# Later next-stage load, reordered first masked unit, and all partial-sum and output stores on SyncE

**Profile.** One profiled execution on the slowest core, in us unless ns is written; L12 is line 12 of the kernel. 1 busy time (PEld: TensorE's weight loads), 2 busy tenths in 40 slices (PEclk: granted clock), 3 DMA queues, 4 the chain that ended last, 5 costly groups with the idle time before them and its releaser, 6 DMA issues.

```text
span 3658.0 us, 47192 instructions; the slowest of 8 cores (3644.4 to 3658.0 us)
## 1 busy us (share of the span) xinstructions
PE 3569.5 (98%) x16651; PEld 1631.4 (45%) x16651; DVE 1796.2 (49%) x2127; ACT 499.6 (14%) x754; POOL 355.3 (10%) x629
## 2 busy tenths in 40 slices
PE   5999999999999999999999999999999999979999
PEld 3444444444444444444444444444444444434444
DVE  6554445444454445444443443333444444447776
ACT  6111111111111111111111101110000022200000
POOL 4000000000000000000000000010000001000000
PEclk7999999999999999999999999999999999999999
DMA  8767777777767767769556677669988987788885
GB/s 232 136 141 150 145 140 141 141 135 142 138 143 150 144 138 142 139 137 210 93 99 104 142 167 148 136 137 222 183 182 181 215 182 157 166 210 190 200 193 149
DMA packets 171110, 575.88 MB, mean 157 GB/s; under 512 B 17792, under 2 KB 39936, under 8 KB 165888
## 3 DMA queue, kind: packets, MB, share of 16 engines
q0 software_dynamic: 86400, 304.13, 51.3%
q1 hardware_dynamic: 43344, 187.46, 17.6%
q10 hardware_dynamic: 41136, 81.28, 6.1%
HBM read 785.13 MB, written 91.75 MB: 240 GB/s over the span
## 4 chain that ended last, share of the span: by engine, by line
PE 93%; DMA 5%; DVE 1%; issue 1%; ACT 1%; SPq 0%; POOL 0%; ACTq 0%; DVEq 0%; POOLq 0%
PE bk L475 92%; DMA pt<-ptd 1%; DMA H<-hcd 1%; DMA xs<-x 1%; DMA xt<-xT 1%; DMA gTd<-gb 1%; DMA ptd<-ot 1%; ACT xn L522 0%; ACT X L531 0%; DVE bst L653 0%; DVE Sh L714 0%; DVE X L751 0%; PE bk L406 0%; PE bk L488 0%; ACT m L558 0%
## 5 line engine op out<-in xcount | busy, mean ns | idle before, releaser
L475 PE MATMUL bk<-X,Sh 128*128 128x512 f16 x5504 | 1221.7, 379 | 1.7 <-ACT m L558 1.7
L475 PE MATMUL bk<-X,raw 128*128 128x512 f16 x4976 | 1115.4, 381 | 24.2 <-ACT m L558 13.6
L475 PEld LDWEIGHTS bk<-X,Sh 128*128 128x128 f16 x5504 | 538.3, 98 | 642.3 <-issue 2.7
L475 PEld LDWEIGHTS bk<-X,raw 128*128 128x128 bf16 x4976 | 488.6, 98 | 617.6 <-issue 36.5
L714 DVE TENSOR_TENSOR Sh<-raw,raw 128x2048 f16<-128x2048 bf16 (+2 forms) x262 | 310.2, 1184 | 591.8 <-PE bk L475 571.1
L558 ACT ACTIVATE m<-bk 128x512 f32<-128x512 f32 x445 | 264.5, 597 | 2277.1 <-PE bk L475 1887.5
L475 PE MATMUL bk<-H,Sh 128*128 128x512 bf16 x2580 | 571.5, 379 | 0.0
L475 PE MATMUL bk<-H,raw 128*128 128x512 bf16 x2279 | 513.7, 383 | 14.2 <-ACT m L558 10.8
L475 PEld LDWEIGHTS bk<-H,Sh 128*128 128x128 f16 x2580 | 252.5, 98 | 304.6 <-issue 0.4
L475 PEld LDWEIGHTS bk<-H,raw 128*128 128x128 bf16 x2279 | 224.3, 99 | 289.0 <-issue 25.1
L809 DVE TENSOR_TENSOR m<-m,m 128x512 f32<-128x512 f32 x145 | 100.4, 693 | 443.8 <-ACT m L558 443.8
(11 more groups left out here) (72 smaller groups left out, 1123.8 us busy)
## 6 DMA issues: line engine op xcount, KB each, us to landing
raw<-hwg POOLq DMA_DIRECT2D x172, 512.0 KB, 10.2
raw<-hwu POOLq DMA_DIRECT2D x172, 512.0 KB, 9.5
mk<-mask SPq DMA_DIRECT2D x128, 512.0 KB, 8.7
raw<-hwd POOLq DMA_DIRECT2D x128, 448.0 KB, 9.8
ptd<-ot ACTq DMA_DIRECT2D x64, 512.0 KB, 8.4
pt<-ptd SPq DMA_DIRECT2D x64, 512.0 KB, 9.4
raw<-hwt POOLq DMA_DIRECT2D x64, 512.0 KB, 11.4
raw<-hwd POOLq DMA_DIRECT2D x64, 480.0 KB, 12.5
```

Of the source, the lines that this page charges most:

```text
L475: ins = te.matmul(bank(n, s)[:, :], A[:, k * 128:(k + 1) * 128], B[:, k * 512:(k + 1) * 512], start=(k == 0 and i in first), stop=(k == nk ...
```

**Old kernel.**

- time before, median of 3 runs: 3659.85 us (3658.38 to 4140.59)
- profiled execution: its own time, span of the slowest core: 3659.59 us, 3658.0 us
- spans of the 8 cores: 3644.4 to 3658.0 us
- TensorE busy: 3569.5 us (98%), 16651 matmuls
- VectorE busy: 1796.2 us (49%)
- ScalarE busy: 499.6 us (14%)
- GpSimd busy: 355.3 us (10%)
- chain that ended last: TensorE 93%, DMA 5%, VectorE 1%, ScalarE 1%
- TensorE's longest waits at the products: ScalarE's copies of banks (m): 26.2 us in 6 waits; mask of weights (raw): 7.4 us; H load: 3.4 us; X load: 3.2 us

**Task.**

```python
xn = layernorm(x)                                   # x: 4 x 2048 x 4096, f32
s  = einsum('bsk,nk->bsn', xn, weight * elem_mask)  # mask in 32 x 32 blocks, 4096 x 4096
g  = einsum('th,ih->ti', xn, w_gate) * s_gate       # 11008 x 4096, int32 weights
u  = einsum('th,ih->ti', xn, w_up) * s_up
h  = silu(g) * u
f  = einsum('ti,hi->th', h, w_down) * s_down        # 4096 x 11008
x  = x + s * silu(f)
```

**Modification.** The load of the next stage's first B block (B11) is asked for at the sixth unit of a pass, not right behind its second. SyncE issues the stores of the partial sums and of the outputs, in line with its loads, where ScalarE did. In the first masked unit (UC) the banks of two quarters are copied to ot without g and xT, the combinations follow, and the four multiplications by g and additions of xT (fin) come last. The mask is loaded in two parts, the first ahead of the B loads, the second behind the first xT load. Besides, the last product of the last unit is split in two halves with their own finish, product (1, 0) runs ahead of the last transposes, and a ScalarE copy for the unit after a wide one is moved before the stores.

```diff
@@ values
-V11 = [UD <= n < UC and not A11[n] for n in range(NU)]
+V11 = [UD <= n <= UC and not A11[n] for n in range(NU)]
@@ sync
+                def pstore(n, h):
+                    if h == 0:
+                        if A11[n]:
+                            sy.wait_ge(a11, A11C[n])
+                        else:
+                            sy.wait_ge(v11, V11C[n])
+                        sy.wait_ge(c22, n + 1)
+                    else:
+                        sy.wait_ge(c12, n + 1)
+                        sy.wait_ge(c21, n + 1)
+                    sy.dma_start(qh(d_pt[(n - UD) % 16], h), qh(ot, h)).then_inc(o_st[h], 16)
...
                     if s >= 2:
-                        for h in range(2):
-                            pload(first, h)
-                        for h in range(2):
-                            pload(first + 1, h)
-
-                    sy.wait_ge(prod, PC[first - 1, 6])
-                    if s == 1:
-                        sy.wait_ge(hc_st, 16 * (KOF[1] + KCH[1]))
-                    if s == 3:
-                        sy.wait_ge(xc_st, 64)
-                        sy.dma_start(me0[:, :], d_me[:, 0:256]).then_inc(me0_ld, 16)
-                    bload(s + 1, 0)
-                    if s >= 2:
-                        for v in range(2, 16):
-                            for h in range(2):
-                                pload(first + v, h)
-
+                        pload(first, 0)
+                        pstore(first - 1, 0)
+                        pstore(first - 1, 1)
+                        pload(first, 1)
+                    for v in range(15):
+                        n = first + v
+                        if s >= 2:
+                            pload(n + 1, 0)
+                        if s < 3:
+                            for h in (1, 0) if wide(n) else (0, 1):
+                                pstore(n, h)
+                        if s >= 2:
+                            pload(n + 1, 1)
+                        if v == 5:
+                            sy.wait_ge(prod, PC[first + 4, 0])
+                            if s == 1:
+                                sy.wait_ge(hc_st, 16 * (KOF[1] + KCH[1]))
+                            if s == 3:
+                                sy.wait_ge(xc_st, 64)
+                                sy.dma_start(me0[:, :], d_me[:, 0:256]).then_inc(me0_ld, 16)
+                            bload(s + 1, 0)
+
+                sy.wait_ge(prod, PC[UC - 1, 0])
+                sy.dma_start(me[:, 256:1024], d_me[:, 256:1024]).then_inc(me_ld[0], 16)
                 for i in range(1, 4):
                     sy.wait_ge(prod, PC[UC - 1, i])
                     bload(4, i)
-                sy.dma_start(me[:, :], d_me).then_inc(me_ld, 16)
...
                             sy.wait_ge(fmul, w)
                             sy.wait_ge(fadd, w)
+                            sy.dma_start(qh(d_out[v - 1], h), qh(ot, h)).then_inc(o_st[h], 16)
                         sy.dma_start(qh(gb, h), qh(d_g[v], h)).then_inc(g_ld[h], 16)
                         sy.dma_start(qh(xt, h), qh(d_xT[v], h)).then_inc(xt_ld[h], 16)
+                    if v == 0:
+                        sy.dma_start(me[:, 1024:], d_me[:, 1024:]).then_inc(me_ld[1], 16)
...
@@ tensor
-                    if kd == "c" and (s == 0 or s == 1 and wide(n)):
-                        te.wait_ge(fmul, 4 * (n - UC) + s + 1)
+                    if kd == "c" and s == 0 and not wide(n):
+                        te.wait_ge(fmul, 4 * (n - UC) + 1)
...
+                    if (n, i) == (NU - 1, 6):
+                        for hh in range(2):
+                            if hh:
+                                te.wait_ge(c12, n)
+                            for k in range(nk):
+                                ins = te.matmul(bank(n, 3 + hh)[:, 0:256], A[:, k * 128:(k + 1) * 128],
+                                                B[:, k * 512 + hh * 256:k * 512 + hh * 256 + 256], ...)
+                            ins.then_inc(tl_p, 1)
+                        return
...
                 product(0, 0)
+                product(1, 0)
                 transposes(7)
@@ scalar
-                    if n >= 2:
+                    if n >= 2 and not (wide(n - 1) and n < UC):
                         mcopy(n, 0)
...
                     if not wd:
                         mcopy(n, 2)
+                    elif n < UC:
+                        mcopy(n + 1, 0)
...
-                    if kd == "d" and ps < 2:
-                        for h in (1, 0) if wd else (0, 1):
...
-                            sc.dma_start(qh(d_pt[v], h), qh(ot, h)).then_inc(o_st[h], 16)
...
-                    if kd == "c":
-                        w = n - UC
-                        for h in (1, 0) if wd else (0, 1):
-                            sc.wait_ge(fadd, 4 * w + ((4, 3)[h] if wd else 2 * h + 2))
-                            sc.dma_start(qh(d_out[w], h), qh(ot, h)).then_inc(o_st[h], 16)
@@ vector
+                def direct(n):
+                    ps = npass(n)
+                    for i, k, s, sm, h in ((Q11, 2, 0, v11, 0), (Q21, 3, 1, c21, 1)):
+                        after(n, k)
+                        otfree(n, i)
+                        if ps <= 0:
+                            ve.tensor_copy(q(ot, i), bank(n, s)[:, :]).then_inc(sm, 1)
+                        else:
+                            ve.wait_ge(pt_ld[h], 16 * (n - UD - 15))
+                            ve.tensor_tensor(q(ot, i), bank(n, s)[:, :], q(pt, i), ALU.add).then_inc(sm, 1)
...
+                def widec(n):
+                    nx = LOADS[n + 1]
+                    maskw(n + 1, nx[0])
+                    maskw(n + 1, nx[1])
+                    ssum(n + 1, 0)
+                    maskw(n + 1, nx[2])
+                    ssum(n + 1, 1)
+                    direct(n)
+                    combo(4, 0)
+                    ssum(n + 1, 2)
+                    ve.wait_ge(cp, CC[n, 1])
+                    wide12(n)
+                    combo(4, 1)
+                    wide22(n)
+                    maskw(n + 1, nx[3])
+                    ssum(n + 1, 3)
+                    combo(4, 2)
+                    ve.wait_ge(v11, V11C[n])
+                    fin(n, q(ot, Q11), Q11, 0)
+                    ve.wait_ge(c21, n + 1)
+                    fin(n, q(ot, Q21), Q21, 1)
+                    ve.wait_ge(c12, n + 1)
+                    fin(n, m6[:, :], Q12, 2)
+                    ve.wait_ge(c22, n + 1)
+                    fin(n, m8[:, :], Q22, 3)
```

More of the change, by code:

```diff
@@ L163, in build_nc @@
                                             sem("mcp"), sem("e32_ld"))
-        xc_st, me_st, me0_ld, me_ld, wm = (sem("xc_st"), sem("me_st"), sem("me0_ld"),
-                                                sem("me_ld"), sem("wm"))
+        xc_st, me_st, me0_ld, wm = sem("xc_st"), sem("me_st"), sem("me0_ld"), sem("wm")
+        me_ld = sems("me_ld", 2)
         b_ld = sems("b_ld", 5)
@@ L170, in build_nc @@
         p1, p2, p3, gsl, fmul, fadd = sem("p1"), sem("p2"), sem("p3"), sem("gsl"), sem("fmul"), sem("fadd")
+        tl_p, tl_m, tl_a = sem("tl_p"), sem("tl_m"), sem("tl_a")
         base = (nc.sbuf_base + 63) // 64 * 64
@@ L334, in _ @@
                     bload(4, i)
-                sy.dma_start(me[:, :], d_me).then_inc(me_ld, 16)
                 for v in range(16):
-                    n = UC + v
                     for h in range(2):
@@ L343, in _ @@
                         else:
-                            w = 4 * v - 4 + (4 if wide(n - 1) else 2 * h + 2)
+                            w = 4 * v - 4 + (4 if wide(UC + v - 1) else 2 * h + 2)
                             sy.wait_ge(fmul, w)
                             sy.wait_ge(fadd, w)
+                            sy.dma_start(qh(d_out[v - 1], h), qh(ot, h)).then_inc(o_st[h], 16)
                         sy.dma_start(qh(gb, h), qh(d_g[v], h)).then_inc(g_ld[h], 16)
                         sy.dma_start(qh(xt, h), qh(d_xT[v], h)).then_inc(xt_ld[h], 16)
-                for h in range(2):
-                    sy.wait_ge(o_st[h], 16 * 48)
+                    if v == 0:
+                        sy.dma_start(me[:, 1024:], d_me[:, 1024:]).then_inc(me_ld[1], 16)
+                sy.wait_ge(fadd, 62)
+                sy.dma_start(qh(d_out[15], 0), qh(ot, 0)).then_inc(o_st[0], 16)
+                sy.wait_ge(fadd, 63)
+                sy.dma_start(q(d_out[15], Q12), q(ot, Q12)).then_inc(o_st[1], 16)
+                for hh in range(2):
+                    cols = slice(1536 + 256 * hh, 1792 + 256 * hh)
+                    sy.wait_ge(tl_a, hh + 1)
+                    sy.dma_start(d_out[15][:, cols], ot[:, cols]).then_inc(o_st[1], 16)
+                sy.wait_ge(o_st[0], 16 * 48)
+                sy.wait_ge(o_st[1], 16 * 50)
             @blk.gpsimd
@@ L429, in released @@
                     else:
-                        te.wait_ge(c21, n + 1 if n < UC else n)
+                        te.wait_ge(c21, n + 1)
                 def product(n, i):
@@ L473, in product @@
```

(92 more changed lines are left out.)

**Effect.** Run time went down by 0.8%.

The changed kernel took 3631.69 us, the median of four runs, where the kernel before took 3659.85 us; the ratio is 0.992, with a 95% interval of 0.9891 to 0.9949. The predicted time was 3631 us.

What follows compares the result with a forecast made beforehand. TensorE was taken to bound the kernel, with gaps only at changes of stage. Second pass 6, masked stage 16, clock 5 and start and end 2 sum to 29 us won, so 3631 us, range 3614 to 3655.

Steps and rivals of the forecast that it cites:

- 2 for start and end: At the kernel's start and the split last product: about 2 us more won.
- 6 us of the 14.2: Second and third down passes: of TensorE's 14.2 us idle time, 6 us saved by a shorter store; the rest stays with B loads.
- keep 8 of the 24.2 us and win 16: Masked stage: of TensorE's 24.2 us idle time, 8 us stay because m6's copy still waits for g; 16 us are won.
- the mask behind xT for 8 us: Masked stage: moving 1.6 MB of mask behind the xT load moves about 8 us at 189 GB/s.
- About 5 us: Granted clock, 0.98 on average in both stage-change stretches against 1.00 in quiet ones: about 5 us recoverable, an estimate.
- The way to a slower time: Partial-sum stores and loads in one queue delay each other: 1 us lost in each of 16 units, 3676 us; slower by over 2% 0.02.

**Why the prediction was right or wrong.**

The main cause: the change gains where the stage changes, by taking waits of TensorE away at two places. At the start of the masked product idle time fell from 22.4 to 11.8 us (median of the cores) and the granted clock rose from 0.927 to 0.974; at the start of the second down pass idle time fell from 7.6 to 2.6 us. Undoing parts one by one on top of each other gave, in ratios to the kernel before: whole change 0.992; the first masked unit's order put back 0.9935; its mask as one load too 0.9952; stores by ScalarE too 0.9959; the next stage's first B load (B11) early too 0.9998. So the later B11 is worth about 0.4% when ScalarE issues the stores, and that step is clear of the intervals. The three parts that act on the masked unit give about 0.4% together; their two intervals, 0.9891 to 0.9949 and 0.9941 to 0.9977, overlap a little, but the idle time there does not leave it open: 11.8 us with them, 22.5 us without.

- **The predicted time was met (3631 us, measured 3631.69), but by luck in part: errors cancel.** The direction was right, and the interval of the ratio, 0.9891 to 0.9949, lies clear of 1. The sum was 6 us for the second pass, 16 for the masked stage, 5 for the clock and 2 for start and end. Read in the traces it is about 4, 10, 8 and at most 3 us, together some 25 us, where the spans of the two slowest cores differ by 25.9 us.
- **Second pass: the mechanism was right, "6 us of the 14.2" somewhat too much.** The step took the store's 19.31 us in the chain for a result of B11 loading beside it, and put the store at its median of 8.4 us afterwards. In the window that it read, 2520 to 2960 us, idle time fell by 3.8 us (14.2 to 10.4); at the second pass alone by 5.0 us, and at the third, which begins with 6.5 us where it was 6.1, by nothing. The mechanism was shown: with order, mask and stores as before, asking for B11 early took one core's idle time from 3.8 to 9.6 us and the store in the chains from 13.55 to 15.52 us (or none) to 20.82 to 22.99 us. So the store became shorter, but did not come down to its median. The rest stayed with the load of partial sums behind the three B loads, as foreseen: 31.66 us after.
- **Masked stage: the step that failed is "keep 8 of the 24.2 us and win 16".** It was too large by some 6 us: in its own window, on the slowest cores, 14.3 us stayed and 9.9 us were won (10.6 us at the stage's start, median of the cores). Before, TensorE's 24.2 us were 3.21 us for a B load, 7.39 us for masked weights and 13.64 us for a copy that waited for VectorE's work on the first unit. After, they were 5.72 us for B loads, none for masked weights and 8.58 us for a copy. The step kept one wait of 8 us, for a copy; it put the B loads at nothing. It also named three causes side by side: two banks copied out early, combinations ahead, and the mask behind xT for 8 us. The runs showed that these replace each other. With the order alone put back idle time was 11.8 us, with the mask's second part alone put ahead of xT 9.7 us, against 11.8 us with both in; only both put back brought 18.2 us. With the new order a late xT no longer holds up the mask of the second unit, and with the mask behind xT, xT is not late; one is enough. With both put back TensorE waited 6.5 to 9.3 us for a mask that VectorE could apply only after xT.
- **What stayed was put in the wrong place.** The step kept its 8 us for ScalarE's copy into the buffer m6, which waits until VectorE has multiplied by the first unit's g. After the change that g and xT had landed when VectorE came to them on the slowest core, and no core's VectorE waited for them longer than 1.01 us at a time. The long wait, 8.58 us, is near the 8 us by chance. It came a unit later: VectorE finishes the first unit last, its single g and xT buffers come free at 3269 us, and the second unit's xT load, asked for at 3270 us, takes 15.41 us.
- **The stores' part was missed.** The prediction priced SyncE's stores only as a risk. In the masked stage ScalarE's store made its next copy wait for the finished first unit: with order and mask as before, idle time was 18.2 us with SyncE storing and 22.5 us with ScalarE storing. With the new order this part is hidden too: with the stores alone put back it was 10.6 us.
- **The clock was undersized.** "About 5 us" became about 8, by estimate: 6 us in the masked stage and 2.4 us at the second pass (busy time by difference in clock). This made up for half of what the masked term had too much. The start showed 2.3 us less idle time, but the kernels with the new start lie between 40.8 and 42.8 us and one with the old start at 42.2 us, so it is not clear of the spread.
- **The way to a slower time did not come.** Loads and stores of partial sums in one queue were feared to delay each other. The loads' median, 9.4 us on the slowest core before and 12.0 us on the slowest after (8.0 to 9.4 and 8.3 to 12.0 us over the cores), rose a little, and TensorE did not idle within the second pass before or after (0.0 us between 2600 and 2840 us).

What ScalarE's earlier copy, the early product and the split last product give each was not tried. With these three alone left in, the ratio was 0.9998 with an interval of 0.9984 to 1.0012. In that run the second pass began with 8.8 to 13.6 us of idle time, above the 4.8 to 8.2 us of the kernel before; whether one of the three costs something there while B11 is early is open, and so is how much of B11's 0.4% belongs to that.

**What to carry to other kernels.**

When several edits relieve one wait, their prices need not add: work out which release comes last with all of them in, and expect the next one there; here it was the same wait one unit on, and the loads ahead of it. Before calling a part useless because putting it back alone costs nothing, put back its substitutes with it. A large prefetch asked for early was paid here by the small transfers beside it that stood in the chain; ask for it when nothing waits for a small one.

**What the runs showed of the hardware.**

A 0.5 MB load of partial sums took 31.66 us, and up to 42 us before, right behind three B loads of 1.9 MB, where its median is 9.4 us; and a 0.5 MB store from another engine's queue took 21.41 us beside a 1.8 MB load, where the median on that core was 8.1 us. A second queue was thus no way around a large transfer here. The Trainium skill, "Trainium Kernel Development and Optimization", section Key Constraints, says that transfers issued by SyncE, ScalarE and GpSimd run on the same 16 DMA engines and interleave, and that issuing from several only saves issue time. The runs agree in that the stores' queue alone changed nothing (0.9913 beside 0.992). They add that the issuing engine sets which transfer starts first: with B11 early, SyncE's program asked for it 2 us after the stores (core 0; median idle time 5.1 us at the second pass); with ScalarE storing and the masked unit's parts put back as well, B11 was asked for 5 us ahead of them (11.9 us).

Idle time at a stage change cost more than its length here. In the kernel before, right behind the wait of 13.64 us, TensorE went on at the lower of its two levels, 1.2 GHz (0.50; 2.4 GHz is 1.00): seven matmuls took 3.15 us, where 32 take 7.07 us at 1.00. The window 3297 to 3300 us of its slowest core:

```profile
3297.00:3300.00 3.00, 2.59 (x7) 0.94 (x8) 2.83 (x4) 1.25 (x3) 0.00 (x0) 0.50 0.54 158
```

With 10.6 us less idle time in the masked stretch the granted clock's mean rose from 0.927 to 0.974, which by the estimate above gave back another 6 us.
